# A mixture-of-experts block whose first matrix contracts over 128 + 64 rows instead of 96 + 96

## The chip, the cores and the metric

The kernel runs on one core of a Trainium2 chip. The metric is the device time of one execution in microseconds (us), median over runs. The profile is that of one execution; its stamps are counted from the first instruction of that execution.

## The reference, cut to what matters

One vision-transformer block on 1024 tokens of width 192. Patch embedding, an attention with a layernorm, a second attention (inside the feed-forward block) and then a mixture of experts, of which the change touches only the first matrix and its bias:

```python
t = layernorm(x, ln2_g, ln2_b).reshape(-1, 192)          # 1024 tokens
logits = t @ gate_w.T + gate_b
top_val, top_idx = jax.lax.top_k(logits, 2)              # two experts of eight for each token
cw = zeros((1024, 8)).at[arange, top_idx].add(softmax(top_val))
for e in range(8):
    he = gelu(t @ w1[e].T + b1[e], approximate=False)    # w1[e]: 768 x 192
    ye = he @ w2[e].T + b2[e]                            # w2[e]: 192 x 768
    out = out + cw[:, e:e + 1] * ye
h = layernorm(h + x + out)
```

All data is fp32.

## The kernel before, in words

The kernel has a front half (embedding, two attentions, gate and ranking; two groups of four tiles of 128 tokens, the order of the stages written out in `ORDER`) and an expert phase. The front half ends by scattering each token's normalised row, its expert weights and its number into `rows_in`, sorted by expert, and by building two tables: `tab_e` (the expert of a block) and `tab_row` (its first row). The expert phase then runs over `BLOCKS` = 23 blocks of 128 rows. Every block has one expert, which is known only at run time, so each engine reads it from `tab_e` into a register (`value_load`) and addresses the expert's weights or bias by that register.

For block i the steps are these, each on its own engine and in the fixed order of that engine's program:

- SyncE loads the 128 rows (`load_rows`, L335) into one of four buffers.
- TensorE, `turn_rows` (L973): two transposes, 96 columns each, so that the 192 features lie on partitions 0 to 95 in two chunks.
- ScalarE, `turn` (L528): copies each chunk out of PSUM to `xgT` with the layernorm's gain and offset (`col`), which are pointers to one value for each partition: 2 activations of 128 columns.
- VectorE, `stage_w1` (L763): copies the expert's first matrix from `w1s` to `w1c`, 2 copies of 768 columns. The bias `b1` is a 97th row of the second chunk and `xgT` has a row of ones for it.
- TensorE, `up` (L979): 6 output tiles of 128 x 128, each from 2 matmuls (96 and 97 rows), to two banks of PSUM: 12 matmuls. Each fp32 matmul appears in the trace as 2 MATMUL records and 2 LDWEIGHTS records.
- ScalarE, `gelu` (L535): 2 activations of 384 columns with no pointer operand.
- TensorE, `down` (L989): 6 matmuls of 192 columns, the second matrix addressed by the register.
- VectorE, `take_y` (L769): adds `b2` (L775) and multiplies by the token's weight (L778).
- GpSimd, `add_rows` (L424): copies the token numbers (L429), a small marker instruction (L433), then an indirect DMA that adds the rows to `acc` in memory (L435). It starts only when the previous block's addition has landed (`s_add`).

TensorE's program runs `up(i+1)`, `turn_rows(i+2)`, `down(i)` for each i. ScalarE's program runs `gelu(i+1)`, `turn(i+2)`. So `up(i+2)` needs `turn(i+2)`, which stands behind `gelu(i+1)` on ScalarE, which needs `up(i+1)`. VectorE's runs `stage_w1(i+2)`, `take_y(i)`; its copy waits until `up(i)` has released the buffer.

After the last addition `acc` is read back in four parts, normalised and written out (L350 to L355, L555 to L563, L803 to L826).

Of the kernel before, what the change touches and what calls it, by code (L numbers as in the profile page):

```python
# [29 lines left out]
P = 128  # L30
# [93 lines left out]
def vit_block(nc, consts, masks, x, w_tok, w_qkv1, b_qkv1, ln_gb, w_out1, b_out1, w_qkv2, w_proj, b_proj, gate, gate_b,  # L124
              w1, b1, w2, b2, out):
    with ExitStack() as ctx:
        def sb(name, shape, dt=F32):
            return ctx.enter_context(nc.sbuf_tensor("sb_" + name, shape, dt))

        def sem(name):  # L130
            return ctx.enter_context(nc.semaphore(name))
# [22 lines left out]
        b2s = sb("b2s", [P, E, D])  # L154
        w1s = sb("w1s", [FC + 1, E, NC_, HID])
        w2s = sb("w2s", [P, E, MH, D])
# [64 lines left out]
        o += 2 * D  # L221
        xgT = qk[0:FC + 1, o:o + 2 * NC_ * P].rearrange("p (b c q) -> p b c q", b=2, c=NC_)
        tok_g = sb("tok_g", [P, 2, 1], I32)
        w1c = big[0:FC + 1, 0:2 * NC_ * HID].rearrange("p (b c n) -> p b c n", b=2, c=NC_)
        hid = big[:, 2 * NC_ * HID:3 * NC_ * HID].rearrange("p (b m q) -> p b m q", b=2, m=MH)
# [29 lines left out]
        s_xgT, s_w1c, s_up, s_hid, s_down, s_y, s_tok_g, s_add = sems("s_xgT s_w1c s_up s_hid s_down s_y s_tok_g s_add")  # L255

        s_fs = [sem(f"s_fs{u}") for u in range(LQ)]
        s_fvar, s_frs, s_off, s_fin, s_fin_a, s_out = sems("s_fvar s_frs s_off s_fin s_fin_a s_out")
# [28 lines left out]
        def _(sp):  # L287
# [32 lines left out]
            for e in range(E):  # L320
                sp.dma_start(w1s[0:FC, e], w1[:, e]).then_inc(s_wmoe, 16)
                sp.dma_start(w1s[FC:FC + 1, e, NC_ - 1, :], b1[e:e + 1]).then_inc(s_wmoe, 16)
                sp.dma_start(w2s[:, e], w2[:, e]).then_inc(s_wmoe, 16)
# [131 lines left out]
        def _(act):  # L455
# [72 lines left out]
            def turn(i, b):  # L528
                act.wait_ge(s_xgfree, i + 1)
                for c in range(NC_):  # L530
                    ins = nc.scalar.activation(xgT[0:FC, b, c], ps[0:FC, b, c * P:(c + 1) * P], ACT.Identity,  # L531
                                               scale=col[:, 2, c:c + 1], bias=col[:, 3, c:c + 1])
                ins.then_inc(s_xgT, 1)

            def gelu(i, b):  # L535
                act.wait_ge(s_up, i + 1)
                for u in range(2):
                    ins = nc.scalar.activation(hid[:, b, u * 3:u * 3 + 3].rearrange("p m q -> p (m q)"),  # L538
                                               ps[:, 2 + 2 * b + u, 0:3 * P], ACT.Gelu)
                ins.then_inc(s_hid, 1)  # L540

            nc.scalar.activation(warm_act[:], minus_half[:, 0:1], ACT.Gelu)
            turn(0, 0)
            turn(1, 1)
# [22 lines left out]
        def _(dve):  # L567
# [185 lines left out]
            s2.done(nc.vector.tensor_scalar(tab_e[:], eof[:], float(E - 1), None, ALU.min))  # L753
            s2.done(nc.vector.memset(xgT[FC:FC + 1], 1.0))
            s2.join()
            nc.vector.tensor_scalar(tab_row[:], rowf[:], float(P), float(E * CAP), ALU.mult, ALU.min).then_inc(s_tab, 1)
            dve.wait_ge(s_tab, 1)
            dve.wait_ge(s_wmoe, 16 * (1 + 3 * E))

# [3 lines left out]
            def stage_w1(i, b):  # L763
                e = expert(i)
                nc.vector.tensor_copy(w1c[0:FC, b, 0], w1s[0:FC, bass.ds(e, 1), 0].rearrange("p o n -> p (o n)"))  # L765
                nc.vector.tensor_copy(w1c[:, b, 1], w1s[:, bass.ds(e, 1), 1].rearrange("p o n -> p (o n)")
                                      ).then_inc(s_w1c, 1)

# [61 lines left out]
        def _(pe):  # L830
# [138 lines left out]
            pe.wait_ge(s_tab, 1)  # L969
            pe.wait_ge(s_wmoe, 16 * (1 + 3 * E))  # L970
            keep_warm(32)

            def turn_rows(b, xb, j):  # L973
                pe.wait_ge(s_xg[xb], 16 * (j + 1))
                for c in range(NC_):
                    ins = tr(ps[0:FC, b, c * P:(c + 1) * P], xg[:, xb, c * FC:(c + 1) * FC], ident)  # L976
                ins.then_inc(s_xgfree, 1)

            def up(i, b):  # L979
                pe.wait_ge(s_w1c, i + 1)  # L980
                pe.wait_ge(s_xgT, i + 1)
                for m in range(MH):
                    for c in range(NC_):
                        K = FC + (c == NC_ - 1)
                        ins = mm(ps[:, 2 + 2 * b + m // 3, m % 3 * P:(m % 3 + 1) * P], w1c[0:K, b, c, m * P:(m + 1) * P],  # L985
                                 xgT[0:K, b, c], start=(c == 0), stop=(c == NC_ - 1))
                ins.then_inc(s_up, 1)
# [75 lines left out]
```

## Time and profile before

| | |
|---|---|
| three executions | 296.98, 298.8, 298.73 us; median 298.73 |
| span of the profiled execution (first to last instruction) | 293.7 us |
| own time of the profiled execution | the page gives its span only; the median above is 5.03 us longer |
| mean granted TensorE clock | 0.908 of full speed |
| busy: TensorE, VectorE, ScalarE, GpSimd | 81%, 54%, 43%, 36% |
| front half | to about 156 us |
| expert phase, from the first row load to the last addition | 156.8 to 282.1 us |
| reading back, normalising, writing | 282.1 to 293.7 us |

How to read it: a timeline line has the start, the time from the first start to the last end of the instructions merged in it, the engine, the line of code, the operation and its tile. Durations of neighbouring instructions overlap, so the spacing from start to start is what a sequence costs. Busy shares of the whole span average over stages with different limits; the expert phase has to be read alone.

### The profile page before, as it was taken

What the parts mean: (1) busy time and instruction counts of PE and PEld (TensorE: products, weight loads), DVE (VectorE), ACT (ScalarE), POOL (GpSimd) and SP (SyncE); (2) the same over time, 40 slices, a digit from 0 to 9 for tenths busy, and PEclk for the clock granted to TensorE, in tenths of its full rate; (3) what the DMA queues carried; (4) which work ended last, traced back from release to release, by engine and by line L of the source; (5) the groups of instructions that cost most, each with busy time, mean ns of one, the idle gap of its engine ahead of it and who ended that gap; (6) DMA issues with size and microseconds to landing.
All of it is one profiled execution on the core that took longest, in us unless ns stands there. A gap on an engine that the chain in (4) does not pass through costs nothing.

```text
span 293.7 us, 6744 instructions
## 1 busy us (share of the span) xinstructions
PE 236.8 (81%) x2191; PEld 213.3 (73%) x2192; DVE 158.0 (54%) x589; ACT 127.3 (43%) x395; POOL 106.1 (36%) x147
## 2 busy tenths in 40 slices
PE   7997798686798879868407999999999999999200
PEld 7974587465796568746306999999999999999100
DVE  4398887967339879787682133333333434241114
ACT  1478578643266856954212224242424242423004
POOL 5000460034720064003571036464636363635313
PEclk9999999977699999988557799999999999999855
DMA  7999999999991000000322011313132313231243
GB/s 254 297 250 227 238 237 304 222 218 241 240 324 33 0 0 0 0 0 0 121 85 57 16 29 30 55 27 55 27 55 41 41 30 52 34 48 17 27 121 107
DMA packets 23996, 30.55 MB, mean 104 GB/s; under 512 B 2175, under 2 KB 20673, under 8 KB 23980
## 3 DMA queue, kind: packets, MB, share of 16 engines
q1 hardware_dynamic: 19238, 26.01, 35.6%
q0 software_dynamic: 4080, 3.91, 9.3%
q10 hardware_dynamic: 662, 0.44, 0.5%
q8 instruction: 8, 0.13, 0.2%
q14 instruction: 8, 0.07, 0.1%
HBM read 18.08 MB, written 12.27 MB: 103 GB/s over the span
## 4 chain that ended last, share of the span: by engine, by line
DMA 32%; DVE 25%; PE 13%; POOL 10%; issue 9%; ACT 7%; SPq 1%; POOLq 0%; DVEq 0%; ACTq 0%
DMA acc<-sb_qk,sb_tok_g 28%; DVE sb_big L612 8%; PE ps L849 4%; POOL sb_tok_g L429 4%; DVE sb_big L604 4%; POOL sb_tick L433 3%; PE ps L985 2%; POOL rows_in L402 2%; DVE sb_mx L618 2%; DVE sb_sc L620 2%; DMA sb_xin<-patches 2%; POOL sb_rstd L376 1%; ACT sb_qk L477 1%; PE ps L854 1%; ACT sb_lnT L511 1%
## 5 line engine op out<-in xcount | busy, mean ns | idle before, releaser
L985 PE MATMUL ps<-sb_qk,sb_big 96*128 96x128 f32 (+1 forms) x552 | 66.9, 278 | 0.0
L985 PEld LDWEIGHTS ps<-sb_qk,sb_big 96*128 96x128 f32 (+1 forms) x552 | 66.1, 195 | 0.1
L538 ACT ACTIVATE sb_big<-ps 128x384 f32<-128x384 f32 x46 | 20.1, 488 | 74.7 <-PE ps L985 74.7
L993 PE MATMUL ps<-sb_w2s,sb_big 128*128 x276 | 48.5, 326 | 0.0
L993 PEld LDWEIGHTS ps<-sb_w2s,sb_big 128*128 128x128 f32 x276 | 44.3, 190 | 0.0
L376 POOL TENSOR_TENSOR sb_rstd<-sb_ve,sb_minus_half 128x2 f32<-128x2 f32 (+1 forms) x16 | 10.4, 649 | 89.5 <-DVE sb_ve L644 89.5
L435 POOL DMA_INDIRECT acc<-sb_qk,sb_tok_g x23 | 36.8, 1602 | 6.4 <-POOL sb_tick L433 6.4
L775 DVE TENSOR_TENSOR sb_qk<-ps,sb_b2s 128x192 f32<-128x192 f32 x23 | 8.2, 357 | 55.4 <-PE ps L993 55.4
L429 POOL TENSOR_TENSOR sb_tok_g<-sb_qk,sb_empty 128x1 int32<-128x1 int32 x23 | 11.8, 513 | 59.1 <-DMA acc<-sb_qk,sb_tok_g 45.2
L604 DVE TENSOR_SCALAR sb_big<-sb_qk,sb_cst 96x256 f32<-96x256 f32 x64 | 18.2, 345 | 19.0 <-ACT sb_qk L477 18.9
L612 DVE COPY sb_big<-ps 32x48 f32<-32x48 f32 x128 | 26.6, 208 | 2.1
L490 ACT ACTIVATE sb_big<-ps 32x48 f32<-32x48 f32 x128 | 25.6, 200 | 1.7 <-PE ps L887 0.4
L765 DVE COPY sb_big<-sb_w1s 96x768 f32 x23 | 12.9, 559 | 21.7 <-issue 13.0
L531 ACT ACTIVATE sb_qk<-ps,sb_col 96x128 f32<-96x128 f32 x46 | 18.3, 452 | 11.6 <-PE ps L976 11.6
L849 PE MATMUL ps<-sb_wtok,sb_xin 128*128 128x192 f32 x96 | 19.3, 355 | 1.1 <-DMA sb_xin<-patches 0.9
L849 PEld LDWEIGHTS ps<-sb_wtok,sb_xin 128*128 128x128 f32 x96 | 17.2, 208 | 2.4 <-DMA sb_xin<-patches 1.5
L402 POOL DMA_INDIRECT rows_in<-sb_xd,sb_slot_g x16 | 15.8, 988 | 4.8 <-issue 3.7
L879 PE MATMUL ps<-sb_lnT,sb_wqkv 96*96 96x128 f32 x128 | 15.6, 275 | 2.2 <-ACT sb_lnT L511 2.2
L909 PE MATMUL ps<-sb_cst,sb_sc 128*128 128x128 f32 x48 | 9.0, 299 | 10.3 <-ACT sb_sc L495 10.3
L879 PEld LDWEIGHTS ps<-sb_lnT,sb_wqkv 96*96 96x96 f32 x128 | 14.4, 163 | 3.3 <-ACT sb_lnT L511 2.7
L930 PE MATMUL ps<-sb_wout,sb_aT 96*128 96x192 f32 (+1 forms) x64 | 15.4, 366 | 0.7 <-ACT sb_aT L504 0.7
L909 PEld LDWEIGHTS ps<-sb_cst,sb_sc 128*128 128x128 f32 x48 | 5.8, 152 | 13.0 <-issue 10.6
(137 smaller groups left out, 371.4 us busy)
## 6 DMA issues: line engine op xcount, KB each, us to landing
rows_in<-sb_empty SPq DMA_DIRECT2D x8, 804.0 KB, 15.0
sb_w1s<-w SPq DMA_DIRECT2D x8, 576.0 KB
sb_w2s<-w SPq DMA_DIRECT2D x8, 576.0 KB
sb_qk<-rows_in SPq DMA_DIRECT2D x23, 100.5 KB, 2.0
sb_xin<-patches SPq DMA_DIRECT2D x6, 384.0 KB, 7.9
sb_xin<-patches SPq DMA_DIRECT2D x4, 192.0 KB, 6.7
sb_b2s<-b SPq DMA_DIRECT2D x1, 768.0 KB
acc<-sb_xr SPq DMA_DIRECT2D x1, 768.0 KB, 3.8
```

Source lines behind the costliest of these rows:

```text
L402: nc.gpsimd.indirect_dma_start(out=rows_in, out_offset=bass.IndirectOffsetOnAxis(ap=slot_g[:, u, k:k + 1], axis=0), in_=xd[:, u], in_offse ...
L429: nc.gpsimd.tensor_tensor(tok_g[:, b], xg[:, xb, RW - 1:RW].bitcast(I32), empty[:, 0:1].bitcast(I32), ALU.add).then_inc(s_tok_g, 1)
L435: nc.gpsimd.indirect_dma_start(out=acc, out_offset=bass.IndirectOffsetOnAxis(ap=tok_g[:, b], axis=0), in_=yb[:, b], in_offset=None, comput ...
L490: ins = nc.scalar.activation(vbd_part(t, q, h), v_part(t, q, h), ACT.Copy)
L531: ins = nc.scalar.activation(xgT[0:FC, b, c], ps[0:FC, b, c * P:(c + 1) * P], ACT.Identity, scale=col[:, 2, c:c + 1], bias=col[:, 3, c:c + 1])
L538: ins = nc.scalar.activation(hid[:, b, u * 3:u * 3 + 3].rearrange("p m q -> p (m q)"), ps[:, 2 + 2 * b + u, 0:3 * P], ACT.Gelu)
L604: ins = nc.vector.tensor_scalar(kbd[:, :, h, tokens(t)], kT[:, :, tokens(t)], hmask[0:FC, h:h + 1], None, ALU.mult)
L612: ins = nc.vector.tensor_copy(vbd_part(t, q, h), v_part(t, q, h))
L849: ins = mm(bank(t)[:, 0:D], xin[:, t, k], wtok[:, k], start=(k == 0), stop=(k == KIN - 1))
L879: ins = mm(dst, wqkv2[:, k, kind * D + c * FC:kind * D + (c + 1) * FC], lnT[0:FC, k, t], start=(k == 0), stop=(k == NC_ - 1))
L985: ins = mm(ps[:, 2 + 2 * b + m // 3, m % 3 * P:(m % 3 + 1) * P], w1c[0:K, b, c, m * P:(m + 1) * P], xgT[0:K, b, c], start=(c == 0), stop=( ...
L993: ins = mm(ps[:, 6 + b, 0:D], hid[:, b, m], w2s[:, bass.ds(e, 1), m].rearrange("p o n -> p (o n)"), start=(m == 0), stop=(m == MH - 1))
```

## The change

The contraction over 192 features is split as 128 + 64 instead of 96 + 96. The 128-row piece is one full matmul for each output tile. The 64-row pieces of two neighbouring output tiles (m even, m odd) lie on partitions 0 to 63 and 64 to 127, and so on the upper and lower half of the array's rows; the two tiles of a pair lie in different PSUM banks (`up_bank`). The bias is no longer a row of the matrix but the bias operand of the Gelu, which is one value for each partition and so differs for each output tile: six Gelus of 128 columns, the bias addressed by the expert's register, in place of two of 384. `turn` becomes three activations, since the 64-row chunk is written twice, once to each half. `stage_w1` becomes one copy of 1152 columns. The weights are loaded with five DMAs for each expert in place of three (two pieces for the first 128 rows, one for each half of the paired part, one for the second matrix; the separate bias DMA is gone), and five small DMAs for the layernorm columns (`col2`) and the bias are new near the head of SyncE's queue. The bias is transposed once (one transpose, one copy) after the tables are built, and a memset of the row of ones is gone.

```diff
+KB = D - P
+WU = HID + HID // 2
+N_WMOE = 6 + 5 * E
...
+        def up_bank(b, m):
+            return ps[:, 2 + 2 * b + m % 2, m // 2 * P:(m // 2 + 1) * P]
...
+            sp.dma_start(col2[0:FC, :, 0], ln_gb[:, 2:4, 0], allow_slow_non_contiguous=True).then_inc(s_wmoe, 16)
+            sp.dma_start(col2[FC:P, :, 0], ln_gb[0:P - FC, 2:4, 1], allow_slow_non_contiguous=True).then_inc(s_wmoe, 16)
+            for u in range(2):
+                sp.dma_start(col2[u * KB:(u + 1) * KB, :, 1], ln_gb[P - FC:FC, 2:4, 1], allow_slow_non_contiguous=True).then_inc(s_wmoe, 16)
+            sp.dma_start(b1t[:], b1.rearrange("e (m p) -> (e m) p", p=P)).then_inc(s_wmoe, 16)
...
-                sp.dma_start(w1s[0:FC, e], w1[:, e]).then_inc(s_wmoe, 16)
-                sp.dma_start(w1s[FC:FC + 1, e, NC_ - 1, :], b1[e:e + 1]).then_inc(s_wmoe, 16)
+                sp.dma_start(w1s[0:FC, e, 0:HID], w1[:, e, 0]).then_inc(s_wmoe, 16)
+                sp.dma_start(w1s[FC:P, e, 0:HID], w1[0:P - FC, e, 1]).then_inc(s_wmoe, 16)
+                for u in range(2):
+                    sp.dma_start(w1s[u * KB:(u + 1) * KB, e, HID:WU].rearrange("p (j n) -> p j n", n=P),
+                                 w1[P - FC:FC, e, 1].rearrange("p (j u n) -> p j u n", u=2, n=P)[:, :, u]).then_inc(s_wmoe, 16)
...
             def turn(i, b):
                 act.wait_ge(s_xgfree, i + 1)
-                for c in range(NC_):
-                    ins = nc.scalar.activation(xgT[0:FC, b, c], ps[0:FC, b, c * P:(c + 1) * P], ACT.Identity,
-                                               scale=col[:, 2, c:c + 1], bias=col[:, 3, c:c + 1])
+                nc.scalar.activation(xgT[:, b, 0], ps[:, b, 0:P], ACT.Identity, scale=col2[:, 0, 0:1], bias=col2[:, 1, 0:1])
+                for half in (slice(0, KB), slice(KB, P)):
+                    ins = nc.scalar.activation(xgT[half, b, 1], ps[0:KB, b, P:2 * P], ACT.Identity,
+                                               scale=col2[0:KB, 0, 1:2], bias=col2[0:KB, 1, 1:2])
                 ins.then_inc(s_xgT, 1)
 
             def gelu(i, b):
+                e = act.value_load(tab_e[0:1, bass.ds(i, 1)], min_val=0, max_val=E - 1)
                 act.wait_ge(s_up, i + 1)
-                for u in range(2):
-                    ins = nc.scalar.activation(hid[:, b, u * 3:u * 3 + 3].rearrange("p m q -> p (m q)"),
-                                               ps[:, 2 + 2 * b + u, 0:3 * P], ACT.Gelu)
+                for m in range(MH):
+                    ins = nc.scalar.activation(hid[:, b, m], up_bank(b, m), ACT.Gelu,
+                                               bias=b1s[:, bass.ds(e, 1), m:m + 1].rearrange("p o n -> p (o n)"))
                 ins.then_inc(s_hid, 1)
 
             nc.scalar.activation(warm_act[:], minus_half[:, 0:1], ACT.Gelu)
+            act.wait_ge(s_tab, 1)
+            act.wait_ge(s_wmoe, 16 * N_WMOE)
+            act.wait_ge(s_b1s, 1)
...
-            s2.done(nc.vector.memset(xgT[FC:FC + 1], 1.0))
...
+            dve.wait_ge(s_b1t, 1)
+            nc.vector.tensor_copy(b1s[:].rearrange("p e m -> p (e m)"), ps[:, 5, 0:E * MH]).then_inc(s_b1s, 1)
...
-                nc.vector.tensor_copy(w1c[0:FC, b, 0], w1s[0:FC, bass.ds(e, 1), 0].rearrange("p o n -> p (o n)"))
-                nc.vector.tensor_copy(w1c[:, b, 1], w1s[:, bass.ds(e, 1), 1].rearrange("p o n -> p (o n)")
-                                      ).then_inc(s_w1c, 1)
+                nc.vector.tensor_copy(w1c[:, b], w1s[:, bass.ds(e, 1)].rearrange("p o n -> p (o n)")).then_inc(s_w1c, 1)
...
+            tr(ps[:, 5, 0:E * MH], b1t[:], ident[0:E * MH, 0:E * MH]).then_inc(s_b1t, 1)
             keep_warm(32)
...
                 for m in range(MH):
-                    for c in range(NC_):
-                        K = FC + (c == NC_ - 1)
-                        ins = mm(ps[:, 2 + 2 * b + m // 3, m % 3 * P:(m % 3 + 1) * P], w1c[0:K, b, c, m * P:(m + 1) * P],
-                                 xgT[0:K, b, c], start=(c == 0), stop=(c == NC_ - 1))
+                    mm(up_bank(b, m), w1c[:, b, m * P:(m + 1) * P], xgT[:, b, 0], start=(m < 2), stop=False,
+                       skip_group_check=True)
+                for m in range(MH):
+                    rows, at_col = slice(m % 2 * KB, m % 2 * KB + KB), HID + m // 2 * P
+                    ins = mm(up_bank(b, m), w1c[rows, b, at_col:at_col + P], xgT[rows, b, 1], start=False, stop=True,
+                             skip_group_check=True)
                 ins.then_inc(s_up, 1)
```

## Rows read from the trace of the kernel before

**Rows 1.** Stretches: length, busy us and count of PE, PEld, DVE, ACT, POOL, clock, DMA

```profile
10.00:40.00 30.00, 25.85 (x306) 20.66 (x305) 23.08 (x87) 21.43 (x75) 5.84 (x9) 1.00 1.12 240
160.30:169.40 9.10, 9.10 (x63) 9.10 (x62) 1.03 (x2) 3.23 (x8) 0.00 (x0) 0.81 0.10 24
176.00:261.00 85.00, 85.00 (x668) 85.00 (x667) 30.68 (x70) 27.62 (x72) 43.69 (x54) 1.00 0.27 40
```

**Rows 2.** The timeline of one block in the middle of the expert phase

```profile
203.53 2.84 PE L985 MATMUL ps<-sb_qk,sb_big 96*128 96x128 f32 x24
206.21 0.38 PE L976 MATMUL ps<-sb_cst,sb_qk 128*96 128x128 f32 x2
206.41 0.87 ACT L538 ACTIVATE sb_big<-ps 128x384 f32<-128x384 f32 x2 [3.30 <-PE ps L985]
206.43 2.11 PE L993 MATMUL ps<-sb_w2s,sb_big 128*128 x12
207.16 0.80 ACT L531 ACTIVATE sb_qk<-ps,sb_col 96x128 f32<-96x128 f32 x2
208.38 2.84 PE L985 MATMUL ps<-sb_qk,sb_big 96*128 96x128 f32 x24
208.80 0.36 DVE L775 TENSOR_TENSOR sb_qk<-ps,sb_b2s 128x192 f32<-128x192 f32 x1 [2.02 <-PE ps L993]
210.16 0.56 DVE L765 COPY sb_big<-sb_w1s 96x768 f32 x1 [0.50 <-issue]
210.64 0.55 DVE L766 COPY sb_big<-sb_w1s 97x768 f32 x1
```

**Rows 3.** ScalarE's groups by shape: busy us, mean ns of one, idle before

```profile
L490 ACT ACTIVATE sb_big<-ps 32x48 f32<-32x48 f32 x128 | 25.6, 200 | 1.7 <-PE ps L887 0.4
L538 ACT ACTIVATE sb_big<-ps 128x384 f32<-128x384 f32 x46 | 20.1, 488 | 74.7 <-PE ps L985 74.7
L531 ACT ACTIVATE sb_qk<-ps,sb_col 96x128 f32<-96x128 f32 x46 | 18.3, 452 | 11.6 <-PE ps L976 11.6
L480 ACT ACTIVATE sb_big<-ps,sb_cst 96x256 f32<-96x256 f32 x32 | 13.3, 472 | 0.0
L477 ACT ACTIVATE sb_qk<-ps 96x256 f32<-96x256 f32 x16 | 6.1, 379 | 2.1 <-PE ps L879 2.1
```

**Rows 4.** ScalarE's timeline in the front half, eight small copies in a row

```profile
20.62 1.68 ACT L490 ACTIVATE sb_big<-ps 32x48 f32<-32x48 f32 x8
```

**Rows 5.** TensorE's timeline in the front half

```profile
39.30 1.91 PE L879 MATMUL ps<-sb_lnT,sb_wqkv 96*96 96x128 f32 x16
41.92 0.33 PE L896 MATMUL ps<-sb_mask_k,sb_mask_q 96*128 96x384 bf16 x1
42.18 0.86 PE L900 MATMUL ps<-sb_big,sb_qk 96*32 96x192 f32 x16
42.97 0.92 PE L889 MATMUL ps<-sb_wqkv,sb_lnT 96*128 96x192 f32 x4
48.42 1.99 PE L879 MATMUL ps<-sb_lnT,sb_wqkv 96*96 96x128 f32 x16 [1.11 <-ACT sb_lnT L511]
```

**Rows 6.** The timeline where the expert phase begins

```profile
158.93 0.42 PE L976 MATMUL ps<-sb_cst,sb_qk 128*96 128x128 f32 x2 [1.42 <-DMA sb_qk<-rows_in]
160.33 7.22 PE L985 MATMUL ps<-sb_qk,sb_big 96*128 96x128 f32 x48
```

**Rows 7.** The timeline where the expert phase ends

```profile
266.60 2.84 PE L985 MATMUL ps<-sb_qk,sb_big 96*128 96x128 f32 x24
272.04 0.36 DVE L778 TENSOR_TENSOR sb_qk<-sb_qk 128x192 f32<-128x192 f32 x1
278.62 1.56 POOL L435 DMA_INDIRECT acc<-sb_qk,sb_tok_g  x1 [0.28 <-POOL sb_tick L433]
```

**Rows 8.** The same end in the chain of waits

```profile
274.07 3.68 DMA acc<-sb_qk,sb_tok_g
```

**Rows 9.** SyncE's queue: the last small load near its head

```profile
7.17 0.31 SPq L302 DMA_DIRECT2D sb_wqkv<-w_qkv  x1
```

**Rows 10.** The page's 40 equal slices, DMA busy in tenths

```profile
DMA  7999999999991000000322011313132313231243
```

More of the change, by code:

```diff
@@ L154, in vit_block @@
         b2s = sb("b2s", [P, E, D])
-        w1s = sb("w1s", [FC + 1, E, NC_, HID])
+        col2 = sb("col2", [P, 2, 2])
+        w1s = sb("w1s", [P, E, WU])
+        b1t = sb("b1t", [E * MH, P])
+        b1s = sb("b1s", [P, E, MH])
         w2s = sb("w2s", [P, E, MH, D])
@@ L221, in vit_block @@
         o += 2 * D
-        xgT = qk[0:FC + 1, o:o + 2 * NC_ * P].rearrange("p (b c q) -> p b c q", b=2, c=NC_)
+        xgT = qk[:, o:o + 2 * 2 * P].rearrange("p (b c q) -> p b c q", b=2, c=2)
         tok_g = sb("tok_g", [P, 2, 1], I32)
-        w1c = big[0:FC + 1, 0:2 * NC_ * HID].rearrange("p (b c n) -> p b c n", b=2, c=NC_)
+        w1c = big[:, 0:2 * WU].rearrange("p (b n) -> p b n", b=2)
         hid = big[:, 2 * NC_ * HID:3 * NC_ * HID].rearrange("p (b m q) -> p b m q", b=2, m=MH)
@@ L255, in vit_block @@
         s_xgT, s_w1c, s_up, s_hid, s_down, s_y, s_tok_g, s_add = sems("s_xgT s_w1c s_up s_hid s_down s_y s_tok_g s_add")
+        s_b1t, s_b1s = sems("s_b1t s_b1s")
         s_fs = [sem(f"s_fs{u}") for u in range(LQ)]
@@ L757, in _ @@
             dve.wait_ge(s_tab, 1)
-            dve.wait_ge(s_wmoe, 16 * (1 + 3 * E))
+            dve.wait_ge(s_wmoe, 16 * N_WMOE)
+            dve.wait_ge(s_b1t, 1)
+            nc.vector.tensor_copy(b1s[:].rearrange("p e m -> p (e m)"), ps[:, 5, 0:E * MH]).then_inc(s_b1s, 1)
             def expert(i):
@@ L969, in _ @@
             pe.wait_ge(s_tab, 1)
-            pe.wait_ge(s_wmoe, 16 * (1 + 3 * E))
+            pe.wait_ge(s_wmoe, 16 * N_WMOE)
+            tr(ps[:, 5, 0:E * MH], b1t[:], ident[0:E * MH, 0:E * MH]).then_inc(s_b1t, 1)
             keep_warm(32)
@@ L974, in turn_rows @@
                 pe.wait_ge(s_xg[xb], 16 * (j + 1))
-                for c in range(NC_):
-                    ins = tr(ps[0:FC, b, c * P:(c + 1) * P], xg[:, xb, c * FC:(c + 1) * FC], ident)
-                ins.then_inc(s_xgfree, 1)
+                tr(ps[:, b, 0:P], xg[:, xb, 0:P], ident)
+                tr(ps[0:KB, b, P:2 * P], xg[:, xb, P:D], ident).then_inc(s_xgfree, 1)
             def up(i, b):
@@ L982, in up @@
                 for m in range(MH):
-                    for c in range(NC_):
-                        K = FC + (c == NC_ - 1)
-                        ins = mm(ps[:, 2 + 2 * b + m // 3, m % 3 * P:(m % 3 + 1) * P], w1c[0:K, b, c, m * P:(m + 1) * P],
-                                 xgT[0:K, b, c], start=(c == 0), stop=(c == NC_ - 1))
+                    mm(up_bank(b, m), w1c[:, b, m * P:(m + 1) * P], xgT[:, b, 0], start=(m < 2), stop=False,
[4 more added lines that the diff above has]
+                             skip_group_check=True)
                 ins.then_inc(s_up, 1)
```

## The prediction

> **What bounds the kernel now.** I read the stretches first. In 176 to 261 us TensorE is busy all of 85.00 us at clock 1.00, ScalarE and VectorE about a third [rows 1]. So the expert phase looks bound by TensorE. The timeline of one block shows it from start to start [rows 2]: `up` starts at 203.53 and the next at 208.38, a period of 4.85 us, made of 24 records in 2.68 (203.53 to 206.21, 0.112 each), transposes 0.22 (to 206.43) and `down` 1.95 (to 208.38, 12 records, 0.1625 each).
>
> The second thing to read in the same rows is a loop that runs through ScalarE. `up` ends at 206.37, `gelu` starts at 206.41, `turn` follows at 207.16 and ends at 207.96, and the next `up`, which needs that `turn`, starts at 208.38. ScalarE's total of a third says nothing of this: in this order its steps have only 0.42 us of slack in each block, because `turn(i+2)` stands behind `gelu(i+1)`, which can't start before `up(i+1)` ends. Without TensorE's other work the loop would take 2.84 + 0.04 + 1.55 + about 0.05 = 4.48 us. The change shortens `up` and lengthens exactly the two ScalarE steps.
>
> A third loop is the additions to memory: landing to the next start costs 0.87 and the DMA 3.68 (274.07 to 277.75, next at 278.62) [rows 7, 8], 4.55 us. It fits under 4.85.
>
> **ScalarE's steps.** A copy of 48 columns takes 200 ns and one of 384 takes 488, 0.857 ns a column; the 256-column copy takes 379 without and 472 with one pointer, and the 128-column `turn`, with two, 452, where the line without pointers gives 269 [rows 3]. So a pointer adds about 92. A Gelu of 128 columns with a bias pointer is then 269 + 92 = 361 ns. From start to start an instruction costs its duration less about 0.10: 0.87 − 0.488 = 0.38, 0.80 − 0.452 = 0.35 [rows 2, 3]. That gives 0.26 for each Gelu. Low bound: eight 48-column copies are spaced 0.21 (1.68 − 0.20 over 7) [rows 3, 4], so 0.21. High bound: 0.21 with the cost of a register address, next paragraph, not hidden, 0.43. I take 0.26, the row of the same kind of instruction.
>
> The trace shows ScalarE's 128-column activation with two pointers at 452 ns [rows 3]. The Trainium skill, ScalarE: Activation LUTs, section What ACT_TABLE_LOAD costs, puts it at 186 ns + 0.833 a column + 93 for each pointer, 479 ns, with 93 ns of overlap between neighbours; the trace is 27 ns below. By the page a Gelu here would be spaced 0.29 instead of 0.26, which speaks against the change a little more: 0.2 us a block, some 4 us in the sum.
>
> The bias is addressed by a register. No ScalarE row shows that. VectorE's L775 does: it starts at 208.80, 0.26 after `down` ended at 208.54, while ScalarE's `gelu`, without a register, starts 0.04 after `up` [rows 2]. So the first dynamic instruction behind a wait starts about 0.22 late; the other five can have their address prepared while the one before runs (L765 and L766, both dynamic, are spaced 0.48 with durations of 0.56) [rows 2]. I take 0.22 once a block; the bounds are 0 and 0.22 on each of the six. The `value_load` itself stands ahead of the wait and lies under `up`.
>
> `gelu` then costs 6 × 0.26 = 1.55 up to the start of `turn`; `turn` 2 × 0.35 + 0.45 = 1.15. Together 2.70 against 1.55 before. The link from the end of `up` to the next `up` is 0.04 + 0.22 + 2.70 + 0.05 = 3.01 us. TensorE's other work in it (transposes and `down`, 2.17) is covered by it.
>
> **`up`.** Six full matmuls: 12 records × 0.112 = 1.34. Six half ones: 12 records. No row shows two halves of the rows at work together. The nearest is the scores: 16 records of 192 columns on four column strips take 42.18 to 42.97, 0.79 us, where in series at 0.1625 they would take 2.6 [rows 2, 5]. So strips do run side by side. I take full overlap, 11 × 0.056 = 0.61; the other bound is none, 11 × 0.112 = 1.23. Going over to another split of the array: the 384-column bf16 record ahead of the scores is followed after 0.26, where 384 columns at 2.4 GHz are 0.16: 0.10 [rows 5]; bounds 0 and 0.2. The last record runs on 0.27 (2.84 − 23 × 0.112) [rows 2], and a `up` that starts from a stall costs 0.08 more (1.99 against 1.91) [rows 5]. Sum 1.34 + 0.10 + 0.61 + 0.27 + 0.08 = 2.40, against 2.84.
>
> **The period.** 2.40 + 3.01 = 5.41 us against 4.85. TensorE's own work would be 1.34 + 0.10 + 0.61 + 0.06 + 0.10 + 0.22 + 1.95 = 4.38, so it now stands still about 1 us in every block. The 0.47 us it was meant to win are lost, and the stall appears before `up`, waiting for `turn`.
>
> **The rest.** Start: the third activation of `turn(0)` delays `up(0)` by about 0.2. The clock was 0.81 over 160.3 to 169.4 [rows 1], so 2 × 0.19 × 9.1 = 3.5 us of half speed; at half speed 12 records are 2.6 and the paired ones up to 1.3, so `up(0)` and `up(1)` end near 166.5 against 160.33 + 7.22 = 167.55 [rows 6]: −1.05. Middle: from the end of `up(1)` to that of `up(22)` there are 21 periods: 21 × 0.56 = +11.8. So `up(22)` ends at 280.1 against 269.44 (266.60 + 2.84) [rows 7]. End: before, the last landing at 282.10 is 12.66 after it. After, `down(21)` ends 2.2 later, its row result 0.86 after that as now (272.40 − 271.54), then GpSimd's steps 0.87, the DMA 3.5 (278.62 to 282.10), 0.87 and the last DMA 3.5: 11.8. Total −1.05 + 11.8 − 0.9 = **+9.8 us**, working unrounded.
>
> `stage_w1`: 1152 columns once instead of two copies; at 0.48 for 768 columns [rows 2] it is about 0.75 for 1.04, done some 2 us after `down`, well before it is needed; if it lay on the path it would be a gain of 0.3. The new transpose, copy and waits at the start lie beside the first row load, which is there only at 158.93 [rows 6] as before; if that cover went they would cost under 1 us. The memset gone there (0.48) is covered likewise. The five small loads are issued near 4.5 to 7 us, ahead of the weights that end with L302 at 7.17 [rows 9] and of the second group's inputs, each about 0.35 of SyncE's queue: 2 us of delay for work that is wanted over 15 us later; uncovered they would cost 2 to 3 us. The expert weights are queued by 40 instead of 24 DMAs; the queues are busy to slice 12, about 88 us, and all but empty for the next seven slices, to 140 us [rows 10], so 65 us of cover. Rows and additions in the expert phase come from queues that the change does not touch.
>
> The profiled execution has a span of 293.7; the median of runs is 298.73, 5.03 more, which I carry over. 298.73 + 9.8 = **308.5 us**.
>
> **Rivals.**
>
> 1. The pairs do not run side by side, because two loads of 128 weight columns follow each other for each pair. For: TensorE's weight loads are busy all the time too [rows 1]. Against: they overlap the matmuls in every row, and the scores' strips overlap. `up` is 3.02, the period 6.03: 21 × 0.62 = 13 and 1.3 at the start more, **323 us**.
> 2. The registers cost every Gelu: spacing 0.43, a block 0.85 more at most. With half of it, 0.4: 8.4 more, **317 us**.
> 3. The other side: ScalarE's link is cheap. Its place is the end of `up` to the next `up`. Gelus spaced 0.21, no register delay, and no refill or switch cost: 3.01 − 0.30 − 0.22 = 2.49 and `up` 2.22, period 4.71: −0.14 × 21 = −2.9, −2.0 from the ends, **294 us**. It decides for faster from a link under 2.4 us. For: short copies do reach 0.21 [rows 4]. Against: those have no pointer. With only some of it, a link of 2.4 to 2.7, the time is **within 1%**, 296 to 301.
> 4. The clock falls in the new stalls. At half speed `up` and the period grow by 2 us and more: over **340 us**. Against: with TensorE busy 86% in 10 to 40 us the clock stayed at 1.00 [rows 1], and here it would be about 81%.
>
> That the half pieces are computed at full price is rival 1; no other way is seen in which the change would not do what it says.
>
> The Trainium skill, TensorEngine Tiling (Array Packing), Key Properties, says that separate array tiles load weights and multiply in parallel, and that changing the tiling mode drains the engine. By the first half rival 1 does not happen; no run here shows it for halves of the rows. By the second, a block pays the drain twice; the 0.10 above is what one change cost in the trace [rows 5].
>
> **Chances.** Forecast (period 5.2 to 5.7, 303 to 315 us) 0.54; rival 1 0.17; rival 2 0.08; rival 4 0.03; within 1% 0.09; faster 0.09. One per cent, 3 us, is about what a measurement of this kernel can tell from no change. Slower by over 1% is 0.82, within 0.09, faster 0.09. The forecast's own range is 303 to 315. The range for 8 in 10 takes in rivals 1 and 2 up to 324 and a part of the within-1% case down to 300.
>
> **What would show it.** Right: in the timeline of a block ScalarE runs from the end of `up` without a gap through six Gelus and three Identities, about 2.9 us, then `up` starts; TensorE waits about 1 us for the last Identity; the page gives ScalarE over 55% and TensorE under 90% in the middle of the phase; the additions now wait for VectorE instead of for their own DMA. The 12 half records take about 0.7 us. Wrong: no gap ahead of `up`, spacings of the Gelus of 0.2, or half records spaced 0.11.

## The result, and the profile after

The changed kernel takes 309.88 us (median of 4 runs, 308.66 to 310.82); the kernel before, measured again beside it, 297.86 (296.15 to 298.8). The ratio is 1.0449, with a 95% interval of 1.0397 to 1.0501: the change costs 12 us. The forecast was 308.5. Some executions are granted a lower clock and take over 1.5% longer; the ratios leave them out.

The stretch from 176 to 261 us of the changed kernel, with length, busy us and count of PE, PEld, DVE, ACT and POOL, clock, DMA share and GB/s. It answers to the third row of [rows 1]:

```profile
176.00:261.00 85.00, 72.92 (x580) 65.04 (x579) 22.94 (x47) 43.06 (x140) 31.42 (x45) 1.00 0.25 37
```

TensorE was busy all 85.00 us and is now busy 72.92, at the same clock of 1.00. It does less work in a block and needs more time for it. Who makes it wait is in the view of the waits (engine, line, whom it waited for, us in total, times, longest):

```profile
POOL sb_tok_g L447 <- DVE sb_qk L800: 78.3, 22, 14.8
ACT sb_big L558 <- PE ps L1009: 61.5, 23, 3.3
PE ps L1005 <- ACT sb_qk L550: 16.2, 22, 0.8
```

L1005 is the first half of `up` and L550 the last activation of `turn`: 22 waits, 0.75 us each in the middle of the phase. In the kernel before, the view of the waits has no such row. The other two rows are the other side of it: ScalarE waits for the end of `up` (L1009), and GpSimd's additions now wait for VectorE's rows instead of for their own DMA. The same view puts 15 of VectorE's waits ahead of L797 down to the landing of an addition. That landing, of the block just before, falls at about the same time as the end of `down`; the program asks there only for the additions up to two blocks back. L797 starts 0.24 us after the end of `down` (221.34 for 221.10), much as before the change.

One block in the timeline, to be read beside [rows 2]:

```profile
216.33 1.58 PE L1005 MATMUL ps<-sb_qk,sb_big 128*128 128x128 f32 x12 [0.75 <-ACT sb_qk L550]
217.84 0.94 PE L1009 MATMUL ps<-sb_qk,sb_big 64*128 64x128 f32 x12
218.93 1.66 ACT L558 ACTIVATE sb_big<-ps,sb_b1s 128x128 f32<-128x128 f32 x6 [2.74 <-PE ps L1009]
218.98 2.12 PE L1017 MATMUL ps<-sb_w2s,sb_big 128*128 x12
220.44 0.50 ACT L548 ACTIVATE sb_qk<-ps,sb_col 128x128 f32<-128x128 f32 x1
220.78 0.93 ACT L550 ACTIVATE sb_qk<-ps,sb_col 64x128 f32<-64x128 f32 x2
221.85 1.57 PE L1005 MATMUL ps<-sb_qk,sb_big 128*128 128x128 f32 x12 [0.75 <-ACT sb_qk L550]
```

The eye should follow the loop. `up` runs from 216.33 to 218.78 (2.45 us). ScalarE starts 0.15 later, runs six Gelus (218.93 to 220.44, 1.51) and three Identities (to 221.71, 1.27), and 0.14 later the next `up` starts. The sum is the period, 5.52 us, against 4.85. The end of `down` (218.98 + 2.12 = 221.10) lies 0.75 ahead of that start: that is the wait in the bracket.

That the additions to memory set the new period is excluded by e1 below, where the same additions run at a period of 4.53 us.

### The profile page after: what moved, and what is told of

Its sections match the earlier page's. It is cut to its first block, busy times and chain, and to the rows that moved or that the text cites. A ratio compares the mean times of both kernels' runs of the same rounds, so it can differ in the third digit from the quotient of the medians.

```text
span 308.4 us, 7066 instructions
## 1 busy us (share of the span) xinstructions
PE 238.1 (77%) x2192; PEld 202.4 (66%) x2193; DVE 151.8 (49%) x566; ACT 155.4 (50%) x511; POOL 98.2 (32%) x147
## 4 chain that ended last, share of the span: by engine, by line
PE 30%; DVE 24%; ACT 21%; issue 11%; DMA 6%; POOL 4%; ACTq 2%; SPq 1%; DVEq 0%; POOLq 0%
PE ps L1005 12%; DVE sb_big L635 7%; PE ps L1009 7%; ACT sb_qk L550 6%; ACT sb_big L558 6%; PE ps L871 4%; DVE sb_big L627 4%; DMA acc<-sb_qk,sb_tok_g 2%; POOL rows_in L420 2%; PE ps L952 2%; DVE sb_mx L641 2%; DVE sb_sc L643 2%; ACT sb_qk L548 2%; DMA sb_xin<-patches 1%; POOL sb_rstd L394 1%
## 5 line engine op out<-in xcount | busy, mean ns | idle before, releaser
L558 ACT ACTIVATE sb_big<-ps,sb_b1s 128x128 f32<-128x128 f32 x138 | 38.1, 375 | 61.5 <-PE ps L1009 61.5
L1005 PE MATMUL ps<-sb_qk,sb_big 128*128 128x128 f32 x276 | 37.6, 288 | 16.2 <-ACT sb_qk L550 16.2
L1005 PEld LDWEIGHTS ps<-sb_qk,sb_big 128*128 128x128 f32 x276 | 33.8, 197 | 22.3 <-issue 22.2
L797 DVE TENSOR_TENSOR sb_qk<-ps,sb_b2s 128x192 f32<-128x192 f32 x23 | 8.2, 358 | 75.4 <-DMA acc<-sb_qk,sb_tok_g 50.3
L453 POOL DMA_INDIRECT acc<-sb_qk,sb_tok_g x23 | 39.4, 1715 | 6.4 <-POOL sb_tick L451 6.4
L447 POOL TENSOR_TENSOR sb_tok_g<-sb_qk,sb_empty 128x1 int32<-128x1 int32 x23 | 4.1, 178 | 80.4 <-DVE sb_qk L800 78.3
L789 DVE COPY sb_big<-sb_w1s 128x1152 f32 x23 | 17.6, 763 | 22.2 <-issue 12.3
L1009 PE MATMUL ps<-sb_qk,sb_big 64*128 64x128 f32 x276 | 22.1, 294 | 0.0
L550 ACT ACTIVATE sb_qk<-ps,sb_col 64x128 f32<-64x128 f32 x46 | 21.0, 457 | 0.3
L1009 PEld LDWEIGHTS ps<-sb_qk,sb_big 64*128 64x128 f32 x276 | 17.7, 192 | 2.9 <-issue 0.2
L548 ACT ACTIVATE sb_qk<-ps,sb_col 128x128 f32<-128x128 f32 x23 | 11.3, 490 | 11.6 <-PE ps L999 11.5
```

The costliest lines, as they stand in the source:

```text
L453: nc.gpsimd.indirect_dma_start(out=acc, out_offset=bass.IndirectOffsetOnAxis(ap=tok_g[:, b], axis=0), in_=yb[:, b], in_offset=None, comput ...
L550: ins = nc.scalar.activation(xgT[half, b, 1], ps[0:KB, b, P:2 * P], ACT.Identity, scale=col2[0:KB, 0, 1:2], bias=col2[0:KB, 1, 1:2])
L558: ins = nc.scalar.activation(hid[:, b, m], up_bank(b, m), ACT.Gelu, bias=b1s[:, bass.ds(e, 1), m:m + 1].rearrange("p o n -> p (o n)"))
L789: nc.vector.tensor_copy(w1c[:, b], w1s[:, bass.ds(e, 1)].rearrange("p o n -> p (o n)")).then_inc(s_w1c, 1)
L1005: mm(up_bank(b, m), w1c[:, b, m * P:(m + 1) * P], xgT[:, b, 0], start=(m < 2), stop=False, skip_group_check=True)
L1009: ins = mm(up_bank(b, m), w1c[rows, b, at_col:at_col + P], xgT[rows, b, 1], start=False, stop=True, skip_group_check=True)
```

## The experiments

Times are medians; each ratio is to the kernel before on the same chip, where its median was 297.73 us (e1 to e4), 297.33 (e5 to e8) and 295.92 (e9, e10). The kernels of e2, e3, e5 and e9 compute wrong values, each by what it leaves out or misplaces. The "period" is the distance between two starts of `up` in the middle of the expert phase, at clock 1.00.

| | time, us | ratio (95%) | period, us |
|---|---|---|---|
| before | 297.86 | | 4.85 |
| changed | 309.88 | 1.0449 (1.0397 to 1.0501) | 5.52 |
| e1 changed, turn first | 289.88 | 0.9768 (0.9713 to 0.9824) | 4.53 |
| e2 changed, two wide Gelus | 293.01 | 0.9859 (0.9787 to 0.9931) | 4.65 |
| e3 changed, no pairs | 326.24 | 1.1022 (1.0936 to 1.1108) | 6.18 |
| e4 old matmuls, six Gelus | 310.07 | 1.0437 (1.0339 to 1.0535) | 5.54 |
| e5 changed, fixed bias | 309.01 | 1.0393 (1.0315 to 1.0471) | 5.42 |
| e6 changed, transposed twice | 301.04 | 1.0129 (1.0051 to 1.0207) | 5.09 |
| e7 before, turn first | 297.37 | 1.0002 (0.9957 to 1.0048) | 4.85 |
| e8 changed, full between halves | 311.0 (one run) | | 5.52 |
| e9 turn first, no pairs | 304.98 | 1.0315 (1.0224 to 1.0406) | 5.19 |
| e10 old matmuls, six Gelus, turn first | 296.4 | 0.9981 (0.9935 to 1.0028) | 4.85 |

The theory was that of the prediction: the loop end of `up`, Gelus, `turn`, next `up` sets the time. The rivals were TensorE's new split itself, pairs that do not run together, and the registers.

**e4: the bias move alone.** The matmuls and `turn` stay as before, only the bias goes into the Gelus. The load of the register and the one transpose and copy of the bias ahead of the phase, as in the change, are part of it and are left out of the cut shown here; so are the waits for them.

```diff
-                for u in range(2):
-                    ins = nc.scalar.activation(hid[:, b, u * 3:u * 3 + 3].rearrange("p m q -> p (m q)"),
-                                               ps[:, 2 + 2 * b + u, 0:3 * P], ACT.Gelu)
+                for m in range(MH):
+                    ins = nc.scalar.activation(hid[:, b, m], ps[:, 2 + 2 * b + m // 3, m % 3 * P:(m % 3 + 1) * P], ACT.Gelu,
+                                               bias=b1s[:, bass.ds(e, 1), m:m + 1].rearrange("p o n -> p (o n)"))
...
-                        K = FC + (c == NC_ - 1)
+                        K = FC
```

> The kernel before with only the bias moved: 96 + 96 rows and two-step turn as before, the bias transposed once and added by six Gelus of 128 columns with a register-addressed pointer. Theory A: the loop is 2.84 (up) + 0.15 + 1.51 + 0.80 (turn) + about 0.1 = 5.40 us against 4.85, 21 x 0.55 = +11.5: about 309 us. Rival (the new split and its three-step turn carry the loss): 298 us as before.

310.07 us and a period of 5.54: this half of the change, without any new split, already costs all that the whole change costs. The period is 0.14 over the expected 5.40: `up` from a stall takes 2.92 us instead of 2.84, and it starts 0.15 after `turn`. In its timeline `up` starts late, behind `turn` (L535), though its 24 records are the old ones:

```profile
214.40 2.92 PE L995 MATMUL ps<-sb_qk,sb_big 96*128 96x128 f32 x24 [0.44 <-ACT sb_qk L535]
217.46 1.66 ACT L543 ACTIVATE sb_big<-ps,sb_b1s 128x128 f32<-128x128 f32 x6 [3.20 <-PE ps L995]
218.97 0.82 ACT L535 ACTIVATE sb_qk<-ps,sb_col 96x128 f32<-96x128 f32 x2
219.94 2.25 PE L995 MATMUL ps<-sb_qk,sb_big 96*128 96x128 f32 x18 [0.44 <-ACT sb_qk L535]
```

It follows that in the full change what the new split wins in `up`, its own switch included (2.92 to 2.45 us), is given back by the third activation of `turn` (0.82 to 1.27).

**e2: wide Gelus, without the bias.**

```diff
-                e = act.value_load(tab_e[0:1, bass.ds(i, 1)], min_val=0, max_val=E - 1)
...
-                for m in range(MH):
-                    ins = nc.scalar.activation(hid[:, b, m], up_bank(b, m), ACT.Gelu,
-                                               bias=b1s[:, bass.ds(e, 1), m:m + 1].rearrange("p o n -> p (o n)"))
+                for u in range(2):
+                    ins = nc.scalar.activation(hid[:, b, u::2], ps[:, 2 + 2 * b + u, 0:3 * P].rearrange("p (m q) -> p m q", q=P), ACT.Gelu)
```

> The changed kernel with two Gelus of 384 columns in place of six of 128, without pointer and register; the bias of the first matrix is left out. Theory A: the six Gelus cost 1.51 us of the loop and 0.15 of wait, two cost 0.75 and 0.04, so the period falls from 5.52 by 0.87 to 4.65 us, 18 us less: about 292 us. Rival (the loss comes from the 128 + 64 split on TensorE, not from ScalarE): little change, 305 us or more.

293.01 us, 1.4% faster than before, period 4.65, as the loop gave. The 128 + 64 split is a gain in this kernel, which leaves the bias out; the small Gelus cost more than it wins.

```profile
218.81 0.87 ACT L557 ACTIVATE sb_big<-ps 128x384 f32<-128x384 f32 x2 [2.63 <-PE ps L1007]
219.56 0.46 ACT L548 ACTIVATE sb_qk<-ps,sb_col 128x128 f32<-128x128 f32 x1
```

The two Gelus take 0.75 (218.81 to 219.56) where the six took 1.51.

**e3: no pairs.**

```diff
-                    rows, at_col = slice(m % 2 * KB, m % 2 * KB + KB), HID + m // 2 * P
+                    rows, at_col = slice(0, KB), HID + m // 2 * P
```

> The changed kernel with all 64-row pieces on the lower 64 rows, so that no two can run side by side; the odd output tiles get the wrong piece of the matrix. Theory A (halves of the rows run together, 12 records in 0.94 us): they take 11 x 0.112 + 0.29 = 1.52 us, up is 0.6 longer and the period 6.1 us; 21 x 0.6 = +12.5 and 1 at the start: about 323 us. Rival (the pairs gain nothing by running together, the records are merely short): no change, 310 us.

326.24 us, period 6.18 (0.66 more, where 0.6 was expected). The half records with this edit:

```profile
217.79 1.60 PE L1009 MATMUL ps<-sb_qk,sb_big 64*128 64x128 f32 x12
```

12 records of the same shape take 1.60 us when all lie on the lower half and 0.94 when they alternate (217.84 in the block of the changed kernel above). One record lasts 0.28 to 0.29, so they are spaced (1.60 − 0.29) / 11 = 0.119 against (0.94 − 0.29) / 11 = 0.059: the two halves of the array's rows do run together, at twice the rate, weight loads included. That settles rival 1 against it. The Trainium skill, TensorEngine Tiling (Array Packing), Key Properties, says the same of tiles in general: they execute weight loads and matmuls in parallel.

**e5: the bias at a fixed address.**

```diff
-                e = act.value_load(tab_e[0:1, bass.ds(i, 1)], min_val=0, max_val=E - 1)
...
-                    ins = nc.scalar.activation(hid[:, b, m], up_bank(b, m), ACT.Gelu,
-                                               bias=b1s[:, bass.ds(e, 1), m:m + 1].rearrange("p o n -> p (o n)"))
+                    ins = nc.scalar.activation(hid[:, b, m], up_bank(b, m), ACT.Gelu, bias=b1s[:, 0, m:m + 1])
```

> The changed kernel with the Gelus' bias taken from expert 0 at a fixed address, without the register and its load; the other experts get the wrong bias. Six Gelus with a pointer remain. Theory A: up ends 0.15 us before the first Gelu now, 0.04 with a fixed address as before the change; the spacing of the Gelus (0.25) stays. Period 5.52 - 0.11 = 5.41, 21 x 0.11 = 2.3 us less: about 307.5 us. Rival (each of the six pays for its register): spacing falls to 0.21 or below and the period by 0.3 or more, 303 us or less.

309.01 us against 309.88, within the scatter of these medians, so the time alone doesn't show the 2.3 us that were expected; the trace tells more. The period is 5.42 for 5.52. `up` ends at 218.33 (217.39 + 0.94) and the first Gelu starts 0.05 later, where it started 0.15 later with the register; the six still take 1.51 (218.38 to 219.89).

```profile
217.39 0.94 PE L1007 MATMUL ps<-sb_qk,sb_big 64*128 64x128 f32 x12
218.38 1.66 ACT L557 ACTIVATE sb_big<-ps,sb_b1s 128x128 f32<-128x128 f32 x6 [2.64 <-PE ps L1007]
219.89 0.49 ACT L548 ACTIVATE sb_qk<-ps,sb_col 128x128 f32<-128x128 f32 x1
```

So a register-addressed operand costs 0.10 us once, behind the wait, and nothing on the five that follow. Rival 2 is out: it would have shown in the six.

**e6: `turn` of two activations.** TensorE writes the last 64 features to both halves of the partitions.

```diff
-                tr(ps[0:KB, b, P:2 * P], xg[:, xb, P:D], ident).then_inc(s_xgfree, 1)
+                tr(ps[:, b, P:2 * P], xg[:, xb, KB:D], ident)
+                tr(ps[0:KB, b, P:2 * P], xg[:, xb, P:D], ident).then_inc(s_xgfree, 1)
...
-                for half in (slice(0, KB), slice(KB, P)):
-                    ins = nc.scalar.activation(xgT[half, b, 1], ps[0:KB, b, P:2 * P], ACT.Identity,
-                                               scale=col2[0:KB, 0, 1:2], bias=col2[0:KB, 1, 1:2])
+                ins = nc.scalar.activation(xgT[:, b, 1], ps[:, b, P:2 * P], ACT.Identity,
+                                           scale=col2[:, 0, 1:2], bias=col2[:, 1, 1:2])
```

> The changed kernel with the last 64 features transposed to both halves of the partitions on TensorE (a transpose of features 64 to 191 and one of 128 to 191 over its lower half, one record more), so that turn is two activations of 128 partitions in place of three. Theory A: turn takes 0.34 + 0.49 = 0.83 us in place of 1.27, the period falls by 0.44 to 5.08, 21 x 0.44 = 9 us less: about 301 us. Rival (turn is hidden behind down, TensorE's work counts): no change or 21 x 0.11 = 2 us more, 310 to 312 us.

301.04 us, period 5.09, within 0.01 of what the loop gave. TensorE does more here and the kernel is 9 us faster: the work that counts is ScalarE's between the two matmul groups.

```profile
220.46 0.49 ACT L548 ACTIVATE sb_qk<-ps,sb_col 128x128 f32<-128x128 f32 x1
220.80 0.50 ACT L549 ACTIVATE sb_qk<-ps,sb_col 128x128 f32<-128x128 f32 x1
221.44 0.80 PE L1005 MATMUL ps<-sb_qk,sb_big 128*128 128x128 f32 x5 [0.22 <-ACT sb_qk L549]
```

**e8: the order inside `turn`.**

```diff
-                nc.scalar.activation(xgT[:, b, 0], ps[:, b, 0:P], ACT.Identity, scale=col2[:, 0, 0:1], bias=col2[:, 1, 0:1])
-                for half in (slice(0, KB), slice(KB, P)):
-                    ins = nc.scalar.activation(xgT[half, b, 1], ps[0:KB, b, P:2 * P], ACT.Identity,
-                                               scale=col2[0:KB, 0, 1:2], bias=col2[0:KB, 1, 1:2])
+                def half_turn(half):
+                    return nc.scalar.activation(xgT[half, b, 1], ps[0:KB, b, P:2 * P], ACT.Identity,
+                                                scale=col2[0:KB, 0, 1:2], bias=col2[0:KB, 1, 1:2])
+
+                half_turn(slice(0, KB))
+                nc.scalar.activation(xgT[:, b, 0], ps[:, b, 0:P], ACT.Identity, scale=col2[:, 0, 0:1], bias=col2[:, 1, 0:1])
+                ins = half_turn(slice(KB, P))
```

> The changed kernel with turn's three activations in the order lower half, full 128, upper half. In the changed kernel the second half activation starts 0.47 us after the first, where neighbours with the same two pointers are spaced 0.35. If writing the upper half from the lower partitions costs it, the spacing ahead of the last stays 0.47 and turn 1.27. If it is two neighbours of one kind that read the same source, both spacings are 0.35 and turn is 1.15 us: 21 x 0.12 = 2.5 us less, about 307 us.

```profile
220.99 0.46 ACT L549 ACTIVATE sb_qk<-ps,sb_col 64x128 f32<-64x128 f32 x1
221.33 0.46 ACT L553 ACTIVATE sb_qk<-ps,sb_col 128x128 f32<-128x128 f32 x1
221.81 0.45 ACT L549 ACTIVATE sb_qk<-ps,sb_col 64x128 f32<-64x128 f32 x1
```

The time of the one run, 311.0 us, and the period of 5.52 show no gain. The spacings are 0.34 and 0.48 with another neighbour ahead: the late start belongs to the copy that reads partitions 0 to 63 and writes 64 to 127. It starts when the one before it has ended (221.33 + 0.46 = 221.79), without the usual 0.1 us of overlap. Whether the shift of partitions, the upper half as such or, since this copy is the last of the three in both orders, its place does it was not separated.

**e1: turn first.** Only the order of ScalarE's program is changed. `turn(i+2)` needs TensorE's transposes, which come right behind `up(i+1)`, and not the Gelu; the Gelu is wanted only by `down(i+1)`, a whole `up` later.

```diff
                 for k in range(2):
-                    gelu(2 * j + (k + 1), 1 - k)
                     turn(2 * j + (k + 2), k)
+                    gelu(2 * j + (k + 1), 1 - k)
-            gelu(BLOCKS - 2, 1)
             turn(BLOCKS - 1, 0)
+            gelu(BLOCKS - 2, 1)
             gelu(BLOCKS - 1, 0)
```

> The changed kernel with one edit: ScalarE runs turn(i+2) ahead of gelu(i+1) instead of behind it; same instructions, same work. Theory A (the loop end of up, six Gelus, three Identities, next up sets the period of 5.52 us): the Gelus leave the loop, TensorE is bound by its own rows of 1.54 + 0.87 + 0.27 + 1.95 = 4.63 us, so 21 x 0.89 = 19 us less, less up to 1 us at the end for additions that lag: about 292 us, faster than both kernels. Rival B (the additions take over, whose own loop is 4.55 us and is slowed by VectorE's copies, as before the change): period up to 4.85, 296 us. Rival C (ScalarE's amount of work sets the time, not its order): no change, 310 us.

289.88 us: 2.3% faster than the kernel before and 20 us faster than the changed one, with the same instructions. The period is 4.53, where 4.63 was expected: the 1.54 us taken for the first part of `up` held the 0.08 of a start from a stall, and here nothing stalls. In its timeline TensorE has no wait, and the Gelus lie beside `down` and the next `up`:

```profile
216.12 1.50 PE L1005 MATMUL ps<-sb_qk,sb_big 128*128 128x128 f32 x12
217.56 0.94 PE L1009 MATMUL ps<-sb_qk,sb_big 64*128 64x128 f32 x12
218.70 2.12 PE L1017 MATMUL ps<-sb_w2s,sb_big 128*128 x12
218.90 0.46 ACT L548 ACTIVATE sb_qk<-ps,sb_col 128x128 f32<-128x128 f32 x1 [1.57 <-PE ps L999]
219.26 0.91 ACT L550 ACTIVATE sb_qk<-ps,sb_col 64x128 f32<-64x128 f32 x2
220.19 1.66 ACT L558 ACTIVATE sb_big<-ps,sb_b1s 128x128 f32<-128x128 f32 x6
220.65 1.50 PE L1005 MATMUL ps<-sb_qk,sb_big 128*128 128x128 f32 x12
```

`turn` ends at 220.17 and `up` starts at 220.65, 0.48 later: the slack is back. The Gelus run to 221.85, and `down` of that block begins after 223. The additions (rival B) keep up, at this pace nearly without reserve: GpSimd waits for its own DMA again, with 4.3 to 4.9 us between DMA starts, 4.53 on average.

```profile
176.00:255.00 79.00, 79.00 (x669) 74.65 (x669) 26.25 (x54) 50.09 (x156) 36.31 (x53) 1.00 0.30 45
```

ScalarE is busier than in any other version, 63% of this stretch, and the kernel is the fastest: it was never the amount.

**e7, e9, e10: where the order is worth something.** e7 is the same swap in the kernel before. e9 is e1 with the edit of e3. e10 is e4 with the swap.

> The kernel before with turn(i+2) ahead of gelu(i+1) on ScalarE, nothing else changed. Theory A (it is bound by TensorE's records, with 0.42 us of slack in the ScalarE loop): the period stays 4.85, 298 us, and turning the order round is a gain only where the loop is the bound. Rival (the order alone is the gain seen with the changed kernel, the 128 + 64 split adds nothing): 290 us.

> The turn-first version of the changed kernel (e1, 289.9 us, period 4.53) with all 64-row pieces on the lower 64 rows; the odd output tiles get the wrong piece. Theory A (the turn-first version is bound by TensorE and gets its gain from halves that run together): the half records take 1.60 in place of 0.94 us, the period is 5.19 us, 21 x 0.66 = 14 us more: about 304 us, slower than the kernel before, as two switches of the split are paid and nothing is won. Rival (the turn-first gain comes from elsewhere, the additions or the copies of VectorE): 290 to 295 us.

> The kernel of e4 (old matmuls, six Gelus with the register-addressed bias, 310.1 us, period 5.54) with turn(i+2) ahead of gelu(i+1). Theory A (the six Gelus cost only because they stand between up and turn): they leave the loop and lie under TensorE's 4.85 us a block, 298 us, as the kernel before. Rival (the Gelus' reads of PSUM or ScalarE's larger load slow TensorE as well): 300 us or more.

e7: 1.0002, nothing; TensorE was the bound and the swap takes slack that nobody needed. e10: 296.4 us, 0.9981 of the kernel before: six Gelus with a register-addressed bias cost 12 us in one place and nothing measurable in the other. e9: 304.98 us, 3% slower than the kernel before; so the gain of e1 is that of the pairs. In e9 the half records end late and TensorE is busy throughout:

```profile
218.15 1.50 PE L1005 MATMUL ps<-sb_qk,sb_big 128*128 128x128 f32 x12
219.58 1.60 PE L1009 MATMUL ps<-sb_qk,sb_big 64*128 64x128 f32 x12
221.11 0.33 PE L998 MATMUL ps<-sb_cst,sb_qk 128*128 128x128 f32 x1
```

## Why the prediction was right, and where its terms were off

The mechanism was the one forecast: the loop through ScalarE, shown by e1, e2, e4 and e6 from four sides. By its steps:

- **A Gelu of 128 columns with a pointer.** Forecast 361 ns, spaced 0.26; measured 375 ns, spaced (1.66 − 0.375) / 5 = 0.257, and 1.51 us to the start of `turn` for 1.55. The Trainium skill, ScalarE: Activation LUTs, section What ACT_TABLE_LOAD costs, has 280 ns + 0.833 a column for an activation with a bias pointer; an estimate from that and its overlap of 93 ns is a duration of 387 and a spacing of 0.29. The measured duration lies between the two forecasts, the spacing is that of the rows.
- **The register.** Forecast 0.22 above the usual 0.04; measured 0.15 in all, so 0.10 to 0.11 for the register (e5). VectorE's L775 was a poor stand-in, about double.
- **`turn`.** Forecast 1.15; measured 1.27. The upper-half copy does not overlap its neighbour (e8): a term that no row showed.
- **From `turn` to `up`.** Forecast 0.05; measured 0.14. The trace of the kernel before has it where `up(0)` starts: `turn(0)` ends at 160.19 and `up(0)` starts at 160.33 [rows 6].

```profile
159.39 0.80 ACT L531 ACTIVATE sb_qk<-ps,sb_col 96x128 f32<-96x128 f32 x2 [11.26 <-PE ps L976]
```

- **`up`.** Forecast 2.40; measured 2.45, of which 0.94 for 0.88 is the paired part. The pairs overlap fully, as taken (spacing 0.059 for 0.056). The switch to halves costs 0.10 as taken: in e1, where nothing stalls, the full part takes 217.56 − 216.12 = 1.44 for 1.34. TensorE's own work of a block is 4.53 in e1 for 4.38; the half records up to the transposes take 0.86 for 0.77 and the transposes 0.28 for 0.22.
- **Period.** 5.52 for 5.41. The link from `up` to `up` is 0.15 + 1.51 + 1.27 + 0.14 = 3.07 for 3.01: a register that was taken too dear and a `turn` that was taken too cheap cancel. Over 21 periods +14.0 (from 169.10 to 285.02, against 167.55 to 269.44) for +11.8.
- **Start.** Forecast −1.05; in the profiled executions +1.55, a miss of 2.6 us in three pieces. First, the rows came 1.24 us later (160.17 for 158.93). This isn't shown to be the change's: in e4 and e10, which differ only in ScalarE's order inside the expert phase, the first transposes start at 158.83 and 160.28. Second, from the first transposes to `up(0)` it took 2.22 us for 1.40, +0.82 for a forecast of +0.2. `turn(0)` alone takes 1.27 for 0.80, +0.47, and the prediction's own terms for `turn`, 1.15 for 0.80, would have given +0.35 instead of 0.2. The rest lies ahead of `turn(0)`; in e1, e3 and e5, where the clock was 1.00 at that point, the path took 1.97. Third, `up(0)` and `up(1)` together were to become 1.25 shorter and took 6.71 for 7.22, 0.51 shorter (162.39 to 169.10). The prediction carried over the clock of 0.81; over the same stretch it was 0.67, at half speed until about 166.4, nearly all of `up(0)`. It was 0.62 to 0.73 there in the kernels with pairs (changed, e1, e2, e5, e6, e8) and 0.81 in those without; why was not tested.

```profile
160.17 0.47 PE L998 MATMUL ps<-sb_cst,sb_qk 128*128 128x128 f32 x1 [1.72 <-DMA sb_qk<-rows_in]
162.39 2.90 PE L1005 MATMUL ps<-sb_qk,sb_big 128*128 128x128 f32 x12 [0.36 <-ACT sb_qk L550]
166.62 1.60 PE L1005 MATMUL ps<-sb_qk,sb_big 128*128 128x128 f32 x12
168.16 0.94 PE L1009 MATMUL ps<-sb_qk,sb_big 64*128 64x128 f32 x12
```

The stretch at the start, the same columns as in [rows 1] and GB/s:

```profile
160.30:169.40 9.10, 8.26 (x55) 6.80 (x56) 0.76 (x1) 4.32 (x13) 0.00 (x0) 0.67 0.14 36
```

- **End.** Forecast −0.9; measured 11.87 against 12.66, −0.8.
- **What lies outside the span.** I carried over 5.03 us, the median less the span of one execution. The profiled execution of the changed kernel shows both: 310.36 in all, 308.4 of span, 1.96 outside. The later executions of the kernel before show 1.8 to 2.0 too, and those with a span of 293.7 took 295.5 to 295.6 us in all. So its profiled execution was a short one, some 2.3 us under the median of 297.86, and the carry-over was 3.1 us too long. Between the two traces the terms sum to +14.8 for a forecast of +9.8; the medians differ by 12.0. The change was forecast 2.2 us too small, and the absolute number came out within 1.4 us (308.5 for 309.88) partly by luck, as it set out from a median of 298.73 that four runs put at 297.86.

The loads and the setup were costed at nothing, with reasons that held. SyncE's queue starts its large fills 3.2 us later (10.77 for 7.52, forecast 2) and ends the weights at about 80 us, still 75 us before they are wanted; no wait for them shows.

Of the prediction's signs, three were off. ScalarE was to be busy over 55% and was 51% (43.06 of 85.00), which its own terms gave, 2.70 of 5.41. The half records were to take about 0.7 us and took 0.94, where the terms of its sum give 0.88. TensorE's wait was to be about 1 us and shows as 0.75, as the view counts from the end of the last record of `down`; from start to start the standstill is 5.52 − 4.53 = 0.99. The others came: no gap on ScalarE through nine activations (2.78 us), TensorE under 90%, and additions that wait for VectorE.

Of the rivals, 1 and 2 are excluded by e3 and e5, and the clock stayed at 1.00 with TensorE busy 86% of the stretch from 176 to 261 us, so 4 did not come. The additions as the bound are excluded by e1. Rival 3 needed a link under 2.4 us; it was 3.07. With e1 the link is no longer in the loop at all, and the kernel is faster; that a reordering could do this was not seen ahead of the result.

## What to carry to other kernels

Where one engine is busy all the time, look for the second loop and its slack before that engine is relieved: here it was 0.42 us of 4.85, in an engine that was a third busy. Work given to an engine costs what its place in the loop makes of it: six small activations with a pointer were 12 us ahead of the operand that the next matmuls needed, and nothing behind it. In an in-order program, issue first what the bound engine wants first; where the loop has slack, as in the kernel before, that gains nothing (e7).

## What the runs showed of the hardware beyond the forecast

- An activation that reads partitions 0 to 63 of PSUM and writes partitions 64 to 127 starts 0.47 to 0.48 us after the one before it, where the others with two pointers start 0.34 after (e8, and the same with either neighbour; each time it was the last of three): no overlap.
- Full-height matmuls followed by half-height ones cost 0.10 us at the switch (e1), and without pairs nearly the same (e9, 219.58 − 218.15 = 1.43 for 1.34). Weight loads of 128 columns for each fp32 record don't keep the pairs from overlapping (0.059 us a record for 0.119). At a stall `up` starts 0.14 us after the end of ScalarE's last activation.
